# Join, first instance norm, the end of the mixer and the start of feed-forward: work moved between engines, one load moved earlier

**Profile.** How to read it: one execution, slowest core, us unless ns; L and a number is a source line. 1 busy time by engine, 2 the same in 40 slices (tenths; PEclk the granted TensorE clock), 3 DMA queues, 4 the chain that set the end, 5 groups by cost and what they waited for, 6 DMA issues and landing times. The chain is left out here.

```text
span 2122.4 us, 99563 instructions
## 1 busy us (share of the span) xinstructions
PE 1842.5 (87%) x37656; PEld 1269.9 (60%) x37656; DVE 1817.2 (86%) x3507; ACT 1575.6 (74%) x3288; POOL 1087.5 (51%) x1176
## 2 busy tenths in 40 slices
PE   4876689999986764999999995889999999999967
PEld 2333378888873334899999993444555554554532
DVE  8899889999996996789889887858888888878865
ACT  7899779888886995999999994755455554555433
POOL 1220089999990003678878882303444545444522
PEclk9976699999996667999999997999999999999979
DMA  1157866666542776445444440312222222222110
GB/s 38 33 130 182 188 144 134 131 133 133 131 98 76 181 179 153 103 106 111 106 105 110 107 95 21 126 39 94 76 89 79 79 89 79 74 89 84 60 58 20
DMA packets 434896, 215.53 MB, mean 102 GB/s; under 512 B 301195, under 2 KB 404267, under 8 KB 434680
## 3 DMA queue, kind: packets, MB, share of 16 engines
q1 hardware_dynamic: 431440, 212.03, 40.5%
q10 hardware_dynamic: 3368, 2.39, 0.4%
HBM read 161.35 MB, written 52.86 MB: 101 GB/s over the span
## 5 line engine op out<-in xcount | busy, mean ns | idle before, releaser
L1037 PE MATMUL pQ<-QM,QX 128*128 128x96 f16 x2880 | 300.3, 227 | 2.6 <-issue 2.6
L1035 PE MATMUL pQ<-neigh_lo,QX 128*128 128x64 f16 x2880 | 293.5, 195 | 1.2 <-issue 1.2
L1035 PEld LDWEIGHTS pQ<-neigh_lo,QX 128*128 128x128 f16 x2880 | 277.0, 103 | 2.3 <-issue 2.3
L1037 PEld LDWEIGHTS pQ<-QM,QX 128*128 128x128 f16 x2880 | 275.4, 104 | 1.9 <-issue 1.9
L1629 PE MATMUL pQ<-QM,QX 128*128 128x64 f16 x2880 | 231.7, 206 | 0.0
L1627 PE MATMUL pQ<-neigh_lo,QX 128*128 128x32 f16 x2880 | 226.9, 182 | 0.0
L2727 POOL TENSOR_TENSOR MT<-cb,decay 128x512 f32 (+1 forms) x128 | 174.8, 1387 | 95.0 <-PE pY L2556 56.0
L1627 PEld LDWEIGHTS pQ<-neigh_lo,QX 128*128 128x128 f16 x2880 | 218.4, 103 | 2.6
L1133 POOL TENSOR_TENSOR Dm<-Sc,mx 128x450 f32<-128x450 f32 x192 | 183.2, 954 | 70.9 <-DVE mx L1093 70.9
L1629 PEld LDWEIGHTS pQ<-QM,QX 128*128 128x128 f16 x2880 | 211.9, 104 | 0.1
L2742 POOL TENSOR_TENSOR sqsum<-sqsum,sq 128x512 f32<-128x512 f32 x56 | 83.8, 1496 | 230.4 <-ACT sq L2590 230.4
(11 more groups left out here) (464 smaller groups left out, 5167.0 us busy)
## 6 DMA issues: line engine op xcount, KB each, us to landing
QM<-scratch_q SPq DMA_DIRECT2D x192, 240.0 KB, 2.6
QX<-scratch_q SPq DMA_DIRECT2D x768, 60.0 KB, 2.2
scratch_q<-QT SPq DMA_DIRECT2D x124, 360.0 KB, 5.1
Wo<-in_out_proj SPq DMA_DIRECT2D x64, 256.0 KB, 2.6
Wg<-in_in_proj SPq DMA_DIRECT2D x62, 256.0 KB, 2.6
Wh<-in_in_proj SPq DMA_DIRECT2D x62, 256.0 KB, 2.8
W_s<-in_in_proj SPq DMA_DIRECT2D x20, 256.0 KB, 2.6
CT<-scratch_c SPq DMA_DIRECT2D x192, 11.2 KB, 2.1
```

The costliest lines, as they stand in the source:

```text
L1035: nc.tensor.matmul(pQ[:, p, u // PB, o + 32:o + BW], qx[u], W["neigh_lo"][:, 0:O], start=False, stop=True, skip_group_check=True)
L1037: last = nc.tensor.matmul(pQ[:, p, u // PB, o:o + BW], qx[u], qm[u], start=False, stop=True, skip_group_check=True)
```

**Old kernel.**

| | before |
|---|---|
| median of 3 runs | 2123.75 us (2123.5 to 2126.64) |
| profiled execution | 2124.16 us |
| its span | 2122.4 us |
| mean granted TensorE clock | 0.922 of full |
| busy PE / DVE / ACT / POOL | 87% / 86% / 74% / 51% of the span |

**Task.**

```python
x = x + xattn(ctx_4096, layernorm(x))        # windows of neighbours, twice
#   feats1 = max_k lrelu(instance_norm(conv1(...)))      feats2 likewise
#   f3 = concat([feats, feats1, feats2]); return lrelu(instance_norm(W_conv3 @ f3))
x = x + mixer(layernorm(x))                  # 64 channel tiles, 8 groups of 8 tiles
#   yg = y * silu(gate)
#   yg = yg * rsqrt(mean over the group's 1024 channels of yg**2 + EPS)
#   out = (yg * gnorm_w) @ out_proj.T
x = x + ffn(layernorm(x))                    # hidden 4 x 344, each with a rank-2 adapter
#   gate = silu(x @ tile(w1q,4).T + 0.5 * x @ a1.T @ b1.T)
#   up   =      x @ tile(w3q,4).T + 0.5 * x @ a3.T @ b3.T
#   out  = (gate*up) @ tile(w2q,4).T + 0.5 * (gate*up) @ a2.T @ b2.T
```

**Modification.**

1. `w_j` is loaded by the keys' block instead of by the first instance norm.
2. Join: POOL adds the latent rows to three of the four token tiles, DVE to the last; DVE's order is changed.
3. The mixer's last group: the row sums stand in the middle of the last output product; ACT takes the square root, DVE the reciprocal with one correction step and the fold straight from PSUM. The other seven groups keep POOL's chain.
4. Feed-forward: two of four normalised tiles and two of four transposed copies are made by ACT; PE adds up `xf` in PSUM by products with the identity; three loads are issued by ACT; `B16` and `L16` are made in fewer DVE operations; `W2`'s conversion stands later.

The diff, without declarations:

```diff
@@ -232,13 +232,14 @@
             sp.wait_ge(keys_stored[1], 16)
             load_keys(sp, 1, mv_key, 0)
             load_keys(sp, 1, st_key, 4)
+            sp.dma_start(fixed["join"][:, :, :], io["conv3"]).then_inc(fixed_in, 16)
             for name in ("rep", "place"):
                 sp.dma_start(fixed[name][:, :], io[name]).then_inc(fixed_in, 16)
             sp.dma_start(fixed["ident"][:, :], io["ident"][0:32, 0:32]).then_inc(fixed_in, 16)
             sp.wait_ge(latn_ready, 4)
             sp.dma_start(scratch["f0"].rearrange("(t p) d -> p t d", p=128), latn[:, :, :]).then_inc(stored, 16)
             sp.wait_ge(stored, 16)
-            sp.wait_ge(fixed_in, 48)
+            sp.wait_ge(fixed_in, 64)
 
...
@@ -1821,7 +1821,6 @@
 
         @block.tensor
         def _(pe):
-            pe.wait_ge(w_in, 16)
             for q in range(TT):
...
@@ -1955,6 +1955,13 @@
             act.wait_ge(var1_ready, 1)
             nc.scalar.activation(root1[:, :, :], var1[:, :, :], ACT.Sqrt).then_inc(root1_ready, 1)
 
+        @block.gpsimd
+        def _(pool):
+            pool.wait_ge(lat_in, 16)
+            for q in range(TT - 1):
+                pool.wait_ge(leaked, q + 1)
+                nc.gpsimd.tensor_tensor(x1[:, q, :], x1[:, q, :], lat[:, q, :], ALU.add).then_inc(added, 1)
+
         @block.vector
         def _(dve):
             v = nc.vector
@@ -1973,14 +1980,15 @@
                 v.scalar_tensor_tensor(back[:, at], mv[:, at, 0], -1.0, rstd[:, at], ALU.mult, ALU.mult)\
                     .then_inc(rstd_ready, 1)
 
-            def add(q):
+            def leak(q):
 
                 dve.wait_ge(normed, q + 1)
-                link(v.scalar_tensor_tensor(x1[:, q, :], x1[:, q, :], SLOPE, x1[:, q, :], ALU.mult, ALU.max))
-                link(v.tensor_tensor(x1[:, q, :], x1[:, q, :], lat[:, q, :], ALU.add))
+                v.scalar_tensor_tensor(x1[:, q, :], x1[:, q, :], SLOPE, x1[:, q, :], ALU.mult, ALU.max).then_inc(leaked, 1)
 
             def spread(q):
 
+                if q < TT - 1:
+                    dve.wait_ge(added, q + 1)
                 link(v.bn_stats(st1[:, q, :], x1[:, q, :]))
                 link(v.bn_aggr(mv1[:, q, :], st1[:, q, :]))
 
@@ -1993,14 +2001,17 @@
                 v.scalar_tensor_tensor(y, y, SLOPE, y, ALU.mult, ALU.max).then_inc(y_ready, 1)
             dve.wait_ge(lat_in, 16)
             scales(0)
-            add(0)
-            add(1)
+            leak(0)
+            leak(1)
             scales(1)
             spread(0)
             spread(1)
-            for q in (2, 3):
-                add(q)
-                spread(q)
+            leak(2)
+            leak(3)
+            dve.wait_ge(leaked, TT)
+            link(v.tensor_tensor(x1[:, TT - 1, :], x1[:, TT - 1, :], lat[:, TT - 1, :], ALU.add))
+            spread(3)
+            spread(2)
             link(v.tensor_scalar(var1[:, 0, :], mv1[:, :, 1], EPS, None, ALU.add))
             link(v.tensor_copy(row[:, 0, :], mv1[:, :, 0]))
             v.tensor_scalar(var1[:, 1, :], mv1[:, :, 1], 1.0 + EPS, EPS * EPS, ALU.mult, ALU.add).then_inc(var1_ready, 1)
...
@@ -2018,6 +2029,7 @@
         fixed = {"ident": sb("ident_g", [32, 32]), "rep": sb("rep", [32, 128]), "place": sb("place", [128, EXT], F16)}
         latn = sb("latn", [128, TT, D])
         w = sb("w_j", [128, 5, 128])
+        fixed["join"] = w
         hmax = [sb("hmax1", [128, 4 * PADN]), sb("hmax2", [128, max(8 * PADN, 4 * EXT + 4 * PADN)])]
         stat = [sb("stat1", [128, 2, 4 * GROUPS]), sb("stat2", [128, 2, 8 * GROUPS])]
...
@@ -2503,6 +2522,15 @@
                                                 start=d + a + b == 0, stop=d == DT - 1 and a == 1)
                 return last
 
+            def squares(t, at):
+
+                pe.wait_ge(hc_ready, (at(2) or (T - 1, 0))[0] + 2)
+                pe.wait_ge(sq_summed, t + 3)
+                for q in range(TT):
+                    last = nc.tensor.matmul(pT[:, q:q + 1], sqsum[:, (U - 1) % 2, q * 128:(q + 1) * 128], ones[:, :],
+                                            start=True, stop=True)
+                last.then_inc(ssq_mm, 1)
+
             def step(k, at):
                 if at(0):
                     t, r = at(0)
@@ -2516,19 +2544,15 @@
                     if k4 == 0:
                         pe.wait_ge(drained, r * 4 + 4)
                     for q in range(TT):
+                        if k4 == U - 1 and ends(r) and q == 2:
+                            squares(t, at)
                         for a, b in ((0, 0), (0, 1), (1, 0)):
                             last = nc.tensor.matmul(pO[:, q, :], yw[:, k4 % 2, a, q * 128:(q + 1) * 128],
                                                     Wo16[:, k4 % 2, b, :], start=k4 + a + b == 0,
                                                     stop=k4 == U - 1 and a == 1)
                     last.then_inc(out_mm, 1)
-                    if k4 == U - 1:
-
-                        pe.wait_ge(hc_ready, (at(2) or (T - 1, 0))[0] + 2)
-                        pe.wait_ge(sq_summed, t + 3)
-                        for q in range(TT):
-                            last = nc.tensor.matmul(pT[:, q:q + 1], sqsum[:, (U - 1) % 2, q * 128:(q + 1) * 128],
-                                                    ones[:, :], start=True, stop=True)
-                        last.then_inc(ssq_mm, 1)
+                    if k4 == U - 1 and not ends(r):
+                        squares(t, at)
                 if at(1):
                     (t, r), k1 = at(1), (k - 1) % U
                     if isinstance(t, int) and t == 0:
...
@@ -2588,12 +2612,18 @@
                                          scale=chan[:, 1, bass.ds(t, 1)]).then_inc(yw_high, 1)
                     act.wait_ge(sq_summed, t + 1)
                     nc.scalar.activation(sq[:, k3 % 2, :], yg[:, k3 % 2, :], ACT.Square).then_inc(sq_ready, 1)
+                    if k3 == U - 1 and ends(r):
+                        nc.scalar.activation(spare[:, :], ones[:, :], ACT.Sqrt)
                 if at(4) and (k - 4) % U == U - 1:
                     t, r = at(4)
-                    act.wait_ge(out_mm, t + 3)
-                    act.wait_ge(folded, r * 4 + 4)
-                    for q in range(TT):
-                        nc.scalar.activation(raw_o[:, q, :], pO[:, q, :], ACT.Copy).then_inc(drained, 1)
+                    if ends(r):
+                        act.wait_ge(ssq_read, r + 2)
+                        nc.scalar.activation(rms[:, 1, :], rms[:, 0, :], ACT.Sqrt).then_inc(root_ready, 1)
+                    else:
+                        act.wait_ge(out_mm, t + 3)
+                        act.wait_ge(folded, r * 4 + 4)
+                        for q in range(TT):
+                            nc.scalar.activation(raw_o[:, q, :], pO[:, q, :], ACT.Copy).then_inc(drained, 1)
                 if at(0):
                     t, r = at(0)
                     act.wait_ge(hid_mm, t + 5)
...
@@ -2654,13 +2685,26 @@
                     dve.wait_ge(ssq_mm, r + 1)
                     v.tensor_scalar(rms[:, 0, :], pT[:, 0:TT], 1.0 / (INNER // GR), EPS, ALU.mult, ALU.add)\
                         .then_inc(ssq_read, 1)
-                    dve.wait_ge(ssq_read, r + 2)
-                    guess = rms[:, 1, :].bitcast(I32)
-                    v.tensor_scalar(guess, rms[:, 0, :].bitcast(I32), 1, None, ALU.logical_shift_right).then_inc(rms_link, 1)
-                    dve.wait_ge(rms_link, r * 16 + 1)
-                    v.tensor_scalar(guess, guess, -1.0, float(0x5F3759DF), ALU.mult, ALU.add).then_inc(rms_link, 1)
+                    if ends(r):
+                        dve.wait_ge(root_ready, 1)
+                        link(v.reciprocal(rms[:, 2, :], rms[:, 1, :]))
+                        link(v.tensor_tensor(rms[:, 3, :], rms[:, 2, :], rms[:, 2, :], ALU.mult))
+                        link(v.tensor_tensor(rms[:, 3, :], rms[:, 3, :], rms[:, 0, :], ALU.mult))
+                        link(v.tensor_scalar(rms[:, 3, :], rms[:, 3, :], -2.0 ** -13, 1.5 * 2.0 ** -12, ALU.mult, ALU.add))
+                        link(v.tensor_tensor(rms[:, 2, :], rms[:, 2, :], rms[:, 3, :], ALU.mult))
+                        dve.wait_ge(out_mm, t + 3)
+                        for q in range(TT):
+                            v.scalar_tensor_tensor(P["acc"][:, q, :], pO[:, q, :], rms[:, 2, q:q + 1],
+                                                   P["acc"][:, q, :], ALU.mult, ALU.add).then_inc(folded, 1)
+                    else:
+                        dve.wait_ge(ssq_read, r + 2)
+                        guess = rms[:, 1, :].bitcast(I32)
+                        v.tensor_scalar(guess, rms[:, 0, :].bitcast(I32), 1, None, ALU.logical_shift_right)\
+                            .then_inc(rms_link, 1)
+                        dve.wait_ge(rms_link, r * 16 + 1)
+                        v.tensor_scalar(guess, guess, -1.0, float(0x5F3759DF), ALU.mult, ALU.add).then_inc(rms_link, 1)
                 for lag in (5, 6):
```

(154 more changed lines are left out.)

**Estimate beforehand.** At each of four changed places it asked what ends last: mixer's end 4.0, feed-forward 2, first instance norm 2.7 and join 1.3 sum to 10 us gained, giving 2113.5 us, range 2110.5 to 2117.5.

**Effect.** The kernel needs nearly the same time, 0.48% less.

| | before | after |
|---|---|---|
| median | 2123.62 us (6 runs, 2119.84 to 2127.29) | 2112.45 us (6 runs, 2110.12 to 2114.18) |
| profiled execution: time, span | 2124.16, 2122.4 us | 2110.97, 2109.2 us |
| ratio to before | | 0.9952, 95% interval 0.9939 to 0.9964 |
| mean granted clock | 0.922 | 0.926 |

The account below looks back on a forecast made before the run.

Parts of the forecast that it names:

- The mixer's end: Mixer's last group: a square root and five DVE operations replace fifteen POOL operations ahead of the fold; 4.0 us gained.
- the placing: Mixer's last group: row sums amid the output matmuls let the fold start at 2039.9 instead of 2043.98 us.
- Feed-forward's first part: Feed-forward up to its first activation: work moved to ACT and PE gains about 2 us net, between 0 and 3.2.
- making the adapters' operands beside the products: Feed-forward, before the first activation: B16 leaves the tail, about 2.2 us.
- the sum's move to TensorE: Feed-forward: xf as 16 more products; PE's work grows 4 to 6 us, without its 2 us gap, full clock sooner.
- First instance norm: First instance norm: PE waits for w_j 2.9 us into the block; loading it early gives back 2.7 us.
- Join: Join: DVE loses three additions, 2.2 us with gaps; its last addition waits for POOL's third, so 1.3 us remain.
- The strongest way to no gain: Feed-forward, join, keys: PE's low clock, POOL's lock and the load's delay erase gains; about 2120 us, or 2124.

**Why the prediction was right, and which terms were mis-sized.**

The prediction gave 2113.5 us, a gain of 10 us in four parts; measured were 2112.45 us, a gain of 11.2 us by the medians and 10.2 by the ratio. The cause of the measured outcome is that the path was shortened at four places, by 12.8 us together in the two traces, of which TensorE's clock took back 2.4 in the last stretch. That the total came so near is in part luck: the four parts were 2.8 us larger in the traces than foreseen, and the clock's loss, which the prediction didn't have, nearly made up for it. By size:

- **The mixer's end: 4.67 us, foreseen 4.0.** With this part alone put back, the stretch from the last square to feed-forward took 13.59 us instead of 9.07 and the kernel 2116.06 us instead of 2112.45. The mechanism was as foreseen: fifteen POOL operations, one after another, held the fold. From the sums' arrival on DVE to the fold it was 4.77 us with them and 1.45 with a square root on ACT and five small DVE operations. The term that was too small was the placing: the prediction put the fold's start 4.3 us after the last output product's start, and it came after 3.7 (2028.57 to 2032.29), since the sums, placed amid the products, reached DVE 1.3 us earlier and the chain behind them ended just after the products did (2032.25 and 2032.13).
- **Feed-forward's first part: 3.91 us in the profiled pair, foreseen 2, at most 3.2.** This is the most mis-sized term. One share was right: making the adapters' operands beside the products instead of after them is 2.2 us (put back alone, first large product to first Silu took 5.38 us instead of 3.12). The share ahead of that was 1.7 us and nearly nothing was counted for it. The low-rank product ran at 2.4 GHz in 3.63 us, where before it took 5.04 at a mean grant of 0.71, the first 2.9 us of it at 1.2 GHz; the sum on PE cost 3.8 us, just under the 4 to 6 foreseen. This share isn't steady: over the four kernels that have the whole of the new feed-forward the first Silu came 19.8 to 22.1 us into the block, against 23.7 and 24.0 with the old form, so the part was worth 1.6 to 4.2 us. With all of feed-forward put back, the kernel took 2114.63 us, 2.2 more.
- **A step that missed: the sum's move to TensorE as a source of gain.** The prediction counted on it to close TensorE's gap of 2 us and to bring the full clock sooner. With the sum alone back on DVE the first Silu came at 20.54 us, within the 19.8 to 22.1 seen with it on PE, and the kernel took 2111.43 us. The low-rank product ran at the full clock there too, although TensorE had paused 1.9 us, and started 11.3 us into the block; with the sum on PE it started at 13.1 to 14.6 us, no earlier in most than the 13.4 and 13.5 of the old form. What brings the clock forward may be the earlier first transposes, 6.0 us into the block instead of 7.7: every kernel with them had the full clock 8.9 to 11.9 us in, the kernel before at 16.3. This isn't shown: in the kernel with the old feed-forward the clock rose 10.4 us in as well and fell again from 13.8 to 17.2 us, after TensorE's pause of 2.5 us. Shown is only that the sum isn't needed for it.
- **First instance norm: 3.13 us, foreseen 2.7.** TensorE's chain ended the block, and its wait for the weights was 2.85 us. With the load put back the block took 15.63 us instead of 11.72 and the kernel 2116.36 us. The excess over the wait is the clock: the same eight products took 5.97 us after the change, 6.24 before it and 6.75 with the load put back, and between 5.44 and 6.75 over the eight kernels. The load is hidden where it now stands: it landed some 40 us before the keys' block ended, and the block behind the keys began at 105.88 us with it and without it.
- **Join: 1.11 us, foreseen 1.3.** With the join alone put back its stretch took 27.49 us instead of 26.39. Three additions less on DVE are 2.2 us; about half of that goes back. DVE's own addition met POOL's third and took 1.63 us instead of 0.69, as foreseen; a small DVE operation beside POOL's second took 0.55 instead of 0.17, which was not foreseen. The Trainium skill, "SBUF — State Buffer", section "Who interferes with whom", states it so: a DVE instruction with two SBUF inputs contends with a GpSimd instruction that reads SBUF, and issue order decides who blocks. By that rule the trace agrees: POOL, released by the leak (DVE's leaky-ReLU operation on that tile), was under way first, and DVE's addition ended 0.55 us after POOL's.
- **Not in the sum: the tail of feed-forward, 2.40 us lost.** The clock fell to 1.2 GHz 1.5 us into the last products instead of 4.2 us into them. It isn't the new feed-forward that does it: with that undone the tail took 8.93 us. Over eight kernels the tail took 6.4 to 8.9 us with the same instructions, in no order of its start time: a tail that began at 2095.8 us took 8.8, one at 2096.5 took 7.0, one at 2099.7 took 8.9 and one at 2102.1 took 6.8. What sets it stays open.

The strongest way to no gain, as the prediction had it, was that TensorE stays at 1.2 GHz through the added products, that POOL takes the whole join's gain and that the early load delays the keys. None came about: the added products took 3.7 to 4.9 us and the low-rank product 3.6, the join kept 1.1 us, and the keys' block ended no later.

What stays open is the share of the clock in the medians. The four parts undone cost 0.8 to 3.9 us each by medians, 10.5 us in all, near the 11.2 measured; by the ratios they cost 8.5 of 10.2. But their intervals overlap, and only the stretches tell the parts apart, each from one trace a kernel. Two splits are read from rows and were not tried alone: the mixer's end into the chain's 3.3 us and the placing's 1.3, and in feed-forward the tiles that ACT makes and the loads that it issues. The rest of the kernel was 2.6 us shorter in the trace after, and I have no cause for that but its own scatter.

**What to carry to other kernels.**

Look at what each block ends with: a chain of tiny operations on one engine between a reduction and the operation that needs it lies on the path with its whole length (here fifteen operations, 4.1 us), and a load issued at a block's start costs its flight (here 2.85 us) if the first instruction of the last-ending engine waits for it. Operands that depend on weights alone should be ready before the product whose result they meet; where they are made behind it, they are on the path. When additions are moved to POOL, place DVE's two-operand SBUF work where POOL is idle, and do not put an engine's urgent copies behind its wait for a load that isn't theirs: where that load came late, TensorE waited 1.64 us for such copies.

**What the runs showed of the hardware.**

- TensorE's granted clock has two levels, and where it changes is not a property of one instruction. The same closing products took 6.36 us with a mean grant of 0.83 and 8.76 with 0.58, and the sum's 32 instructions 3.74 to 4.92 us. A change of 1 or 2 us in a stretch with matmuls is to be read with the clock beside it. The Trainium skill, "TensorE: Matmul & The Clock Gate", section "What's actually happening", has the same two levels; by that page the engine comes out of an idle time at the lower one, and the trace agrees: TensorE had stood idle for 10.5 to 16.9 us ahead of feed-forward's first transposes, and they ran at 1.2 GHz in every kernel.
- POOL's additions of 128x512 took 1.64 us for the first and the third, which started while DVE's leak was still running, and 1.26 us for the second, which didn't; in feed-forward a 115x512 one takes 1.27.
- ACT can load the table for the square root (1.28 us) under another engine's products: a dummy activation on a constant, placed behind the last use of the former table, kept it off the path.
